# Two graph layers on one core: messages ahead of additions, a third one-hot buffer, and small operations of neighbouring parts paired

### Which function is being tuned?

```python
# 6250 nodes of 256 values, 100000 edges sorted by dst, 8 relations, 8 heads of 32
h_all = jnp.einsum('nf,rof->rno', x, W).reshape(r, n, h, d)
h_src = h_all[edge_type, src]
h_dst = h_all[edge_type, dst]
...
w = jnp.exp(scores - amax[dst])
denom = jax.ops.segment_sum(w, dst, num_segments=n) + 1e-12
w = w / denom[dst]
out = jax.ops.segment_sum(h_src * w[..., None], dst, num_segments=n)
...
# second graph layer, then the last experts' router
alpha = jax.nn.softmax(jax.nn.leaky_relu(alpha_l + alpha_r, 0.01), axis=1)
tmp = jnp.einsum('nh,nhd->nd', alpha[:n], xt[col[:n]])
...
xt = layernorm(x + out)
logits = xt @ Wr + br
mu = xt.mean(axis=-1, keepdims=True)
xn = (xt - mu) * jax.lax.rsqrt(var + LN_EPS)
```

### What does the change do?

In `attend0` VectorE does the first half of a step's `messages` ahead of the two `add`s left over from the step before, in the three steps of a window whose weights are already there; in a turning step it does both halves there. The one-hot matrices of the sums get a third buffer. In `attend1` the statistics of the rows of part c+1 and of the normalised rows of part c are stored side by side, so that one chain of `moments`, one square root and one `rsqrt_newton` serve both, 8 chains in place of 14; the chain of the inverse roots comes after the choice of experts, and ScalarE does the exponential of the shares ahead of the part's rows, not behind them.

```diff
-        hotT, hot = s.sb("one_hot_T", [P, 2, ST, P]), s.sb("one_hot", [P, 2, ST, P])
+        hotT, hot = s.sb("one_hot_T", [P, 2, ST, P]), s.sb("one_hot", [P, 3, ST, P])
...
-                if m >= 2:
-                    act.wait_ge(summed, (m - 1) * SG)
-                nc.scalar.activation(flat(hot[:, m % 2, :, :]), off[:, :], ACT.Relu, scale=-1.0, bias=k.ones[:, 0:1]).then_inc(hot_ok, 1)
+                if m >= 3:
+                    act.wait_ge(summed, (m - 2) * SG)
+                nc.scalar.activation(flat(hot[:, m % 3, :, :]), off[:, :], ACT.Relu, scale=-1.0, bias=k.ones[:, 0:1]).then_inc(hot_ok, 1)
...
+                opening = adding and m % WS0 > 0
                 if scoring:
                     relation(n)
+                if opening:
+                    messages(m, 0)
+                if opening and turning:
+                    messages(m, 1)
                 if fading:
                     less_one(w)
...
-                if adding:
+                if adding and not opening:
                     messages(m, 0)
...
-                if adding:
+                if adding and not (opening and turning):
                     messages(m, 1)
...
+        pairs, off2 = s.sb("stats_pair", [P, 2, 2, PART, 6]), s.sb("off2", [P, NT])
+        mean2, rstd2, var2, sd2, tmp2 = (s.sb(n, [P, 2, 2, PART]) for n in ("mean2", "rstd2", "var2", "sd2", "tmp2"))
...
+            def roots(q):
+                act.wait_ge(var2_ok, q + 1)
+                nc.scalar.activation(sd2[:, q % 2], var2[:, q % 2], ACT.Sqrt).then_inc(sd2_ok, 1)
...
-                act.wait_ge(var2_ok, c + 1)
-                nc.scalar.activation(sd2[:, t0:t1], var2[:, t0:t1], ACT.Sqrt).then_inc(sd2_ok, 1)
+                roots(c + 1)
+                act.wait_ge(diff_ok, c + 1)
+                nc.scalar.activation(share[1][:, t0:t1], share[1][:, t0:t1], ACT.Exp).then_inc(share_ok, 1)
                 act.wait_ge(scale2_ok, c + 1)
                 for t in range(t0, t1):
                     row(t)
-                act.wait_ge(diff_ok, c + 1)
-                nc.scalar.activation(share[1][:, t0:t1], share[1][:, t0:t1], ACT.Exp).then_inc(share_ok, 1)
...
+            def variances(q):
+                p = q % 2
+                moments(nc, ch, *(pairs[:, p, :, :, i] for i in (1, 2, 4, 5)), mean2[:, p], var2[:, p], tmp2[:, p])
+                v.sem_inc(var2_ok, 1)
+
+            def inverses(q):
+                p = q % 2
+                v.wait_ge(sd2_ok, q + 1)
+                rsqrt_newton(nc, ch, rstd2[:, p], tmp2[:, p], var2[:, p], sd2[:, p])
...
                 if c:
                     shares(c - 1)
-                v.wait_ge(stat1_ok, t1)
-                moments(nc, ch, *(k.stats[:, part, i] for i in (1, 2, 4, 5)), mean[:, part], var[:, part], tmp[:, part])
-                v.sem_inc(var1_ok, 1)
+                else:
+                    inverses(0)
+                normals(t0, half)
                 if first <= GROUPS:
                     attend(first)
-                v.wait_ge(sd1_ok, c + 1)
-                rsqrt_newton(nc, ch, rstd[:, part], tmp[:, part], var[:, part], sd[:, part])
-                normals(t0, half)
...
-                v.wait_ge(stat2_ok, t1)
-                moments(nc, ch, *(st2[:, part, i] for i in (1, 2, 4, 5)), mean2[:, part], var2[:, part], tmp2[:, part])
-                v.sem_inc(var2_ok, 1)
                 for n in (first, second):
                     if n <= GROUPS:
                         node_stats(n)
-                v.wait_ge(sd2_ok, c + 1)
-                rsqrt_newton(nc, ch, rstd2[:, part], tmp2[:, part], var2[:, part], sd2[:, part])
-                nc.vector.scalar_tensor_tensor(off2[:, part], mean2[:, part], -1.0, rstd2[:, part], ALU.mult, ALU.mult).then_inc(scale2_ok, 1)
+                if c + 1 < len(parts):
+                    v.wait_ge(stat1_ok, parts[c + 1][1])
+                v.wait_ge(stat2_ok, t1)
+                variances(c + 1)
...
                 route.choose(v, ch, t0, t1)
                 nc.vector.tensor_tensor(share[1][:, part], route.best[1][:, part], route.best[0][:, part], ALU.subtract).then_inc(diff_ok, 1)
+                inverses(c + 1)
+                nc.vector.scalar_tensor_tensor(off2[:, part], mean2[:, p, 1, 0:n], -1.0, rstd2[:, p, 1, 0:n], ALU.mult, ALU.mult).then_inc(scale2_ok, 1)
```

More of the change, by code:

```diff
@@ L1041, in total @@
                     t = j * G + u
-                    last = nc.tensor.matmul(sum_b[j][:, 0:W0], hot[:, m % 2, t, :], ring[:, m % RING * ST + t, :], start=(u == 0), stop=(u == G - 1))
+                    last = nc.tensor.matmul(sum_b[j][:, 0:W0], hot[:, m % 3, t, :], ring[:, m % RING * ST + t, :], start=(u == 0), stop=(u == G - 1))
                 last.then_inc(summed, 1)
@@ L1071, in spread_fade @@
                 pe.wait_ge(hot_ok, m + 1)
-                nc.tensor.matmul(side_b[:, GAIN:GAIN + H0], hot[0:1, m % 2, 0, :], fade[0:1, :], start=True, stop=True).then_inc(gain_ps, 1)
+                nc.tensor.matmul(side_b[:, GAIN:GAIN + H0], hot[0:1, m % 3, 0, :], fade[0:1, :], start=True, stop=True).then_inc(gain_ps, 1)
             pick(0)
@@ L1652, in attend1 @@
         wr, br = s.sb("router", [P, DC, E1]), s.sb("router_bias", [P, E1])
-        mean2, rstd2, var2, sd2, tmp2, off2 = (s.sb(n, [P, NT]) for n in ("mean2", "rstd2", "var2", "sd2", "tmp2", "off2"))
-        st2, xn1, out1 = s.sb("stats2", [P, NT, 6]), s.sb("normal_rows", [P, RING2, D]), s.sb("router_rows", [P, RING2, XW])
+        pairs, off2 = s.sb("stats_pair", [P, 2, 2, PART, 6]), s.sb("off2", [P, NT])
+        mean2, rstd2, var2, sd2, tmp2 = (s.sb(n, [P, 2, 2, PART]) for n in ("mean2", "rstd2", "var2", "sd2", "tmp2"))
+        xn1, out1 = s.sb("normal_rows", [P, RING2, D]), s.sb("router_rows", [P, RING2, XW])
         share = [s.sb(f"share{j}", [P, NT]) for j in range(2)]
         codes, hole = s.sb("slot_codes", [P, 2 * (T1 + 2)]), s.sb("slot_empty", [P, 2 * (T1 + 2)])
-        router, stat1_ok, var1_ok, sd1_ok, xn1_ok, stat2_ok, var2_ok, sd2_ok, scale2_ok = (s.sem(n) for n in (
-            "router_loaded", "x_stats_ready", "x_var_ready", "x_sd_ready", "normal_ready", "normal_stats_ready", "normal_var_ready", "normal_sd_ready", "normal_scales_ready"))
+        router, stat1_ok, xn1_ok, stat2_ok, var2_ok, sd2_ok, scale2_ok = (s.sem(n) for n in (
+            "router_loaded", "x_stats_ready", "normal_ready", "normal_stats_ready", "var_pair_ready", "sd_pair_ready", "normal_scales_ready"))
         t1_ps, t1_ok, lg_ps, lg_ok, row_ok, diff_ok, share_ok, word_ok = (s.sem(n) for n in (
@@ L1763, in row @@
                     act.wait_ge(stored1[t % RING2], 16 * (t // RING2))
-                nc.scalar.activation(out1[:, t % RING2, 0:D], xn1[:, t % RING2, :], ACT.Identity, scale=rstd2[:, t:t + 1], bias=off2[:, t:t + 1]).then_inc(row_ok, 1)
+                c, i = divmod(t, PART)
+                nc.scalar.activation(out1[:, t % RING2, 0:D], xn1[:, t % RING2, :], ACT.Identity, scale=rstd2[:, (c + 1) % 2, 1, i:i + 1], bias=off2[:, t:t + 1]).then_inc(row_ok, 1)
+            def roots(q):
+                act.wait_ge(var2_ok, q + 1)
+                nc.scalar.activation(sd2[:, q % 2], var2[:, q % 2], ACT.Sqrt).then_inc(sd2_ok, 1)
             for n in range(AHEAD):
@@ L1768, in _ @@
                 exps(n)
+            roots(0)
             for c, (t0, t1) in enumerate(parts):
@@ L1771, in _ @@
                     exps(2 * c + 2)
-                act.wait_ge(var1_ok, c + 1)
-                nc.scalar.activation(sd[:, t0:t1], var[:, t0:t1], ACT.Sqrt).then_inc(sd1_ok, 1)
                 for t in range(t0, min(t0 + 4, t1)):
@@ L1868, in node_stats @@
                 for t in range(n * 4, n * 4 + size(n)):
-                    nc.vector.bn_stats(k.stats[:, t, :], k.x[:, t, :]).then_inc(stat1_ok, 1)
+                    nc.vector.bn_stats(pairs[:, t // PART % 2, 0, t % PART, :], k.x[:, t, :]).then_inc(stat1_ok, 1)
             def normal(t):
@@ L1874, in normal @@
                     v.wait_ge(row_ok, t - RING2 + 1)
-                nc.vector.tensor_scalar(xn1[:, t % RING2, :], k.x[:, t, :], mean[:, t:t + 1], rstd[:, t:t + 1], ALU.subtract, ALU.mult).then_inc(xn1_ok, 1)
+                nc.vector.tensor_scalar(xn1[:, t % RING2, :], k.x[:, t, :], mean2[:, t // PART % 2, 0, t % PART:t % PART + 1],
+                                        rstd2[:, t // PART % 2, 0, t % PART:t % PART + 1], ALU.subtract, ALU.mult).then_inc(xn1_ok, 1)
             def normal_stats(t):
                 v.wait_ge(xn1_ok, t + 1)
-                nc.vector.bn_stats(st2[:, t, :], xn1[:, t % RING2, :]).then_inc(stat2_ok, 1)
+                nc.vector.bn_stats(pairs[:, (t // PART + 1) % 2, 1, t % PART, :], xn1[:, t % RING2, :]).then_inc(stat2_ok, 1)
             def normals(t0, t1):
@@ L1904, in _ @@
             v.wait_ge(router, 32)
+            ch.link(nc.vector.memset(pairs[:, :, :, :, :], 1.0))
             for n in range(2):
@@ L1910, in _ @@
             node_stats(1)
+            v.wait_ge(stat1_ok, parts[0][1])
```

(9 more changed lines are left out.)

### What does the profiler show before the change?

One profiled execution on the slowest core, in us unless ns is written; L12 is line 12 of the kernel. 1 busy time (PEld: TensorE's weight loads), 2 busy tenths in 40 slices (PEclk: granted clock), 3 DMA queues, 4 the chain that ended last, 5 costly groups with the idle time before them and its releaser, 6 DMA issues. The chain is left out here.

```text
span 3070.8 us, 48415 instructions
## 1 busy us (share of the span) xinstructions
PE 2289.5 (75%) x13240; PEld 1942.5 (63%) x13241; DVE 1833.4 (60%) x4562; ACT 1361.2 (44%) x3021; POOL 1571.4 (51%) x1492
## 2 busy tenths in 40 slices
PE   7999975777777777777774728762233399999998
PEld 6888874666666656666653617652231288888887
DVE  3321125766666677666666783376888665656565
ACT  3444444565555555455551205332440444444444
POOL 0146327777777677677751307455700145555554
PEclk9999976877777777777776559786555599999999
DMA  6456454555554454454584506674520522232331
GB/s 192 147 196 237 191 166 134 140 146 145 135 137 129 135 138 137 129 141 138 133 90 114 171 9 173 124 175 122 120 64 16 168 41 47 45 49 45 49 48 26
DMA packets 188407, 364.18 MB, mean 119 GB/s; under 512 B 44334, under 2 KB 120725, under 8 KB 181582
## 3 DMA queue, kind: packets, MB, share of 16 engines
q0 software_dynamic: 78160, 187.31, 27.8%
q1 hardware_dynamic: 106510, 171.10, 17.0%
q10 hardware_dynamic: 3584, 3.98, 0.5%
HBM read 247.26 MB, written 117.28 MB: 119 GB/s over the span
## 5 line engine op out<-in xcount | busy, mean ns | idle before, releaser
L785 POOL DMA_INDIRECT sum_ring<-h_tab,gnn_edge_row x880 | 840.0, 955 | 318.8 <-issue 256.9
L1042 PE MATMUL sum_bank<-sum_ring,sum_one_hot 128*128 128x264 f32 x1760 | 597.7, 498 | 213.1 <-issue 186.3
L1042 PEld LDWEIGHTS sum_bank<-sum_ring,sum_one_hot 128*128 128x128 f32 x1760 | 406.4, 242 | 323.8 <-issue 214.0
L699 PE MATMUL rows_bank<-rows_w_rows,rows_xnT 128*128 128x264 f32 x1568 | 361.6, 390 | 5.7 <-ACT rows_h_rows L495 5.6
L699 PEld LDWEIGHTS rows_bank<-rows_w_rows,rows_xnT 128*128 128x128 f32 x1568 | 297.0, 192 | 55.3 <-ACT rows_h_rows L495 6.4
L1031 PEld LDWEIGHTS sum_bank<-gnn_dst_half,sum_one_hot_T 128*128 128x128 f32 x1760 | 303.9, 259 | 34.4 <-issue 16.1
L2089 POOL DMA_INDIRECT out_dram<-moe_y,slots_nodes x112 | 188.9, 1686 | 266.6 <-ACT moe_y L2112 249.5
L904 DVE TENSOR_TENSOR nodes_acc<-sum_bank,nodes_acc 128x264 f32 x440 | 188.3, 428 | 195.4 <-PE sum_bank L1042 176.9
L1031 PE MATMUL sum_bank<-gnn_dst_half,sum_one_hot_T 128*128 x1760 | 288.7, 336 | 15.1 <-ACT sum_one_hot_T L824 12.1
L831 ACT ACTIVATE sum_distance_by_lane<-all_iota,gnn_minus_local 128x128 bf16<-128x128 f32 x880 | 267.4, 386 | 0.1
L897 DVE TENSOR_TENSOR sum_ring<-sum_ring,sum_bank 128x1024 f32<-128x1024 f32 x220 | 265.9, 1210 | 1.9 <-ACT sum_ring L845 1.0
(11 more groups left out here) (437 smaller groups left out, 4445.3 us busy)
## 6 DMA issues: line engine op xcount, KB each, us to landing
h_tab<-rows_h_rows SPq DMA_DIRECT2D x49, 1056.0 KB, 4.0
sum_local_rows<-local_tab SPq DMA_DIRECT2D x110, 256.0 KB, 3.6
slots_stage<-in_L_ffn_W_dram SPq DMA_DIRECT2D x16, 1024.0 KB, 6.2
sum_ring<-h_tab,gnn_edge_row POOLq DMA_INDIRECT x880, 2.8
mask_tab<-rows_masks POOLq DMA_DIRECT2D x7, 1560.0 KB
sum_masks<-mask_tab SPq DMA_DIRECT2D x28, 390.0 KB
results<-moe_tiles SPq DMA_DIRECT2D x80, 128.0 KB, 3.3
g_tab<-gnn_rows_out SPq DMA_DIRECT2D x49, 132.0 KB, 3.2
```

The source lines that it names most:

```text
L699: last = nc.tensor.matmul(bank[2 + r % 4][:, 0:W0], norm.xT[:, u, c * P:(c + 1) * P], wx[:, c, r, :], start=(c == 0), stop=(c == DC - 1))
L785: nc.gpsimd.indirect_dma_start(ring[:, t % (RING * ST), :], None, k.h_tab, bass.IndirectOffsetOnAxis(k.edge_row[:, t:t + 1], 0)).then_inc( ...
L1042: last = nc.tensor.matmul(sum_b[j][:, 0:W0], hot[:, m % 2, t, :], ring[:, m % RING * ST + t, :], start=(u == 0), stop=(u == G - 1))
```

### How long did it take before?

| | |
|---|---|
| time, median of 3 (lowest to highest) | 3066.65 us (3058.99 to 3068.37) |
| profiled execution: its own time, its span | 3072.59 us, 3070.8 us |
| TensorE matmul / VectorE / ScalarE / GpSimd busy | 2289.5 / 1833.4 / 1361.2 / 1571.4 us |
| mean granted clock of TensorE | 0.803 of full |

### What was predicted before the run?

GpSimd's gathers were taken as nearly the first layer's bound, VectorE as setting the second layer's pace. Gains of 55 + 24 = 79 us took 3067 to 2988 us, range 2965 to 3025.

### What happened to the run time?

New time over old: 0.9745, so faster.

The changed kernel takes 2989.07 us (median of 10 runs, 2979.48 to 2992.74) against 3065.08 us for the kernel before, measured again beside it (10 runs): a ratio of 0.9745, 95% interval 0.9725 to 0.9765, or 76 us less. The profiled execution has a span of 2988.2 us, 82.6 us under the span before.

A forecast was written before the change was run, and what follows sets the result against it.

The forecast's parts named there:

- The cap: First layer: savings beyond some 1.5 us a window are not gained, as gathers then run back to back; waiting totals 61.9 us.
- a saving of some 4 us a window: First layer: VectorE and TensorE estimated to save 4 us per four-step window, against 1.5 us needed.
- 1.7 us in which TensorE stood idle for the messages: First layer, turning step: this idling before TensorE's sums goes; in other steps about a microsecond of the same kind.
- a little shorter: First layer, five steps behind the last gather: a little shorter, counted within the 55 us.
- 55 predicted: First layer's whole gain, 55 us: nearly all 61.9 us of waiting, plus slightly shorter steps behind the last gather.
- The second layer: Six of seven parts lose a 2.4 us chain and a 1.7 us exponential wait: 4.1 us each, about 24 us.
- the first part waits for its gathers as before: Second layer: the first of seven parts still waits for its gathers, so no gain was counted there.
- The pairs of 16 columns: Second layer: paired statistics have 16 columns in place of 8, taken as free.
- The rival: First layer: TensorE's slow clock makes windows about 44 us, 67 us more, time about 3110 us; slower given 0.03.

### Why was the prediction right?

The forecast was 2988 us, 79 us less; measured were 2989.07 us, 76.0 us less than the kernel before by the medians and 82.6 us less by the profiled spans.

*The main cause* is the first graph layer. There GpSimd gathers 880 tiles at 0.953 us each and 0.295 us of issue between two, 1.25 us a gather, and before the change it stood another 61.9 us because ring slots were not yet summed. With VectorE's messages ahead of its additions these waits fell to 8.8 us and the stretch of the gathers from 1157.4 to 1105.8 us. That the gathers bound the layer after the change and not before is shown by leaving one gather in eight out of both: 135.3 us less in this stretch after the change, 12.5 us less before it. The chain was not shortened by a higher clock of TensorE where it gained most: 20 of the steps in which the scores are turned took 17.3 us on average at a granted clock of 0.75 of full speed before, and 13.3 us at 0.73 after.

*The cap.* The prediction took a saving of some 4 us a window of four steps where 1.5 us was needed (read from one window; over all of them 51.6 / 27.5 = 1.9 us were gained), and so counted the waits, not the work that moves. That was the step that carried it. With the new order in the turning steps alone, or with one half of the messages less ahead in them, the gathers took the same 1109 us: what a variant saves beyond what the gathers need is not gained. The 4 us were too low, and it cost nothing: with one gather in eight left out, a window took 35.3 us on average (970.5 us for 27.5 windows) and GpSimd still waited only 5.7 us in all for the sums, so the chain of VectorE and TensorE fits 35.3 us, against 42.1 us before (1157.4 / 27.5). Some of that may be the granted clock, 0.84 to 0.91 there.

*Where the chain was shortened* the prediction saw only in part. It counted 1.7 us in which TensorE stood idle for the messages in the turning step, and a microsecond in the others. The turning step became 4.0 us shorter on average. By the waits most of this was idle time of VectorE: it stood 85.2 us in 28 turning steps, 3.0 us each, until TensorE had turned the scores, and stands 3.8 us in all now that it does the messages meanwhile. With only one half of the messages there, which takes 1.2 us, that wait is 6.6 us in all.

*Behind the last gather.* The five steps there were to get "a little shorter", without a term of their own; it was 6.2 us (62.5 to 56.3 us), in the one stretch in which the chain's own speed counts. With the 51.6 us of the gathers' stretch the first layer gave 57.8 us, for 55 predicted.

*The third one-hot buffer* got no term of its own, and rightly as far as the gathers go: with the buffer alone taken back they wait 8.2 us for sums where they waited 8.8, and the kernel stays at a ratio of 0.9731 (0.9687 to 0.9775) to the kernel before, beside 0.9745.

*The second layer*, where the chains of two neighbouring parts are done as one, was put at 4.1 us for each of six parts, 24 us in all. From the first choice of experts to the last it was 24.4 us, 30.7 to 26.6 us a part where they were read: seven and five small operations of 0.20 us, 2.4 us, and the wait for the exponential of the shares, 10.8 us in six parts or 1.8 us each. The step that failed, by a little, was "the first part waits for its gathers as before": up to its choice it became 3.4 us shorter (51.2 to 47.8 us). Before the change VectorE waited 4.63, 2.37 and 0.22 us for the second, third and fourth batch of gathered rows, after it 4.52, 0.58 and nothing: by the fourth the first part hung on VectorE nearly as much. Up to that batch it gained 2.1 us; the other 1.3 us lie between it and the choice, about the six operations of 0.20 us (the inverse roots and the offset) that moved behind the choice and are paid there. What gave the 2.1 us was not isolated. The pairs of 16 columns were nearly free: seven links in 1.46 us, from the start of the first to the end of the last, for 1.40. A kernel with the second layer's change alone was 24.4 us faster (ratio 0.9892, 0.9845 to 0.9939, an interval of some 15 us to either side), with 27.8 us gained in the stage, so no large part was given back behind it.

Part of the wait for the exponential was the change of ScalarE's tables. Timeline of ScalarE in the kernel before, and in the changed one:

```profile
2153.88 4.04 ACT L1764 ACTIVATE gnn_router_rows<-gnn_normal_rows,gnn_off,gnn_rstd 128x256 f32<-128x256 f32 x8 [3.70 <-DVE gnn_off L1940]
2157.93 1.28 ACT L1786 ACT_TABLE_LOAD   x1
2159.23 0.21 ACT L1786 ACTIVATE gnn_share<-gnn_share 128x8 f32<-128x8 f32 x1
```

```profile
2096.37 1.28 ACT L1792 ACT_TABLE_LOAD   x1
2099.69 0.21 ACT L1792 ACTIVATE gnn_share<-gnn_share 128x8 f32<-128x8 f32 x1 [2.04 <-DVE gnn_share L1965]
2100.89 4.04 ACT L1771 ACTIVATE gnn_router_rows<-gnn_normal_rows,gnn_off,gnn_rstd 128x256 f32<-128x256 f32 x8 [0.99 <-DVE gnn_off L1967]
```

Before, VectorE began the difference of the logits at 2157.29, while ScalarE's rows ran until 2157.92 (2153.88 + 4.04); a table load of 1.28 us came behind them, so that the exponential began at 2159.23; after, the load has been done 2.04 us before the exponential can begin. A part has two loads where it had four. The Trainium skill, page "ScalarE: Activation LUTs", section "What ACT_TABLE_LOAD costs", gives 1283 ns for a load, which the traces show, and 1380 ns of drain with it, which they don't: in the kernel before the load starts 0.01 us after the end of the rows, and the exponential 0.02 us after the load.

*The rival*, that closer packing of TensorE's work would hold TensorE at the lower level of its clock (1.2 GHz) and make a window 44 us, did not come. Here are two stretches of the kernel before and the same two of the changed one: stretch and length, busy us and instructions of PE, PEld, DVE, ACT and POOL, then the granted clock, the DMA engines' busy share and GB/s.

```profile
700.00:900.00 200.00, 152.62 (x650) 125.74 (x650) 133.35 (x267) 114.38 (x227) 146.84 (x154) 0.78 0.52 140
1100.00:1300.00 200.00, 152.28 (x637) 125.60 (x637) 134.76 (x271) 107.59 (x213) 143.53 (x151) 0.76 0.49 134
```

```profile
700.00:900.00 200.00, 146.23 (x683) 121.29 (x683) 144.85 (x291) 116.43 (x233) 151.58 (x160) 0.82 0.53 144
1100.00:1300.00 200.00, 141.32 (x687) 116.90 (x685) 144.76 (x295) 117.02 (x232) 151.60 (x159) 0.84 0.53 144
```

TensorE did 8% more matmuls in the second stretch (687 for 637) and was granted more, 0.84 for 0.76 of full speed. From 900 to 1100 and from 1300 to 1500 us the difference is smaller, 0.80 for 0.77 and 0.85 for 0.80. The higher clock did not make the time: the gathers bound it. Why the clock rose was not tested.

### What carries over to other kernels?

Where a queue of gathers runs behind a ring, split its idle time into issue and waiting for slots: the waiting is the most that a faster consumer can give in that stretch (here 61.9 us), and in this kernel each variant that saved more than that gave nearly all of it (48 to 52 us). Once the wait has moved to the consumer (here 219.7 us for gathered rows), further work on the consumer's order pays only behind the last gather; the next gain is in the gathers. A chain of operations whose cost is in their number, not in their columns, gets shorter by doing two neighbours in one (here 2.4 us a part), where a stage hangs on that engine alone.

### What did the runs show of the hardware?

A gather of 128 rows of 1056 bytes held GpSimd for 0.953 us and 0.295 us of issue, and 110 gathers less gave 135.3 us in the changed kernel, 1.23 us each. The Trainium skill, page "DMA: Bandwidth & Descriptors", section "Anatomy of one DMA — SWDGE (gpsimd) path", calls the time of generating descriptors small and variable. For a chain of gathers these runs show GpSimd's 1.25 us a gather as the bound, while the DMA engines were busy 0.53 of the time; how much of it is the generating, no trace splits.

TensorE's granted clock was not lowered, on average, by denser work in this layer. With seven gathers in eight it was 0.91 of full speed in a stretch with 790 matmuls, and 0.84 and 0.85 in the two of 200 us behind it (772 and 786 matmuls); the kernel before had 0.76 to 0.80 in such stretches, with 625 to 668 matmuls. Single turning steps of the changed kernel ranged from 0.52 to 0.87. The first of these stretches:

```profile
700.00:900.00 200.00, 151.08 (x790) 126.08 (x789) 164.42 (x330) 141.43 (x280) 151.56 (x160) 0.91 0.56 152
```
